# Opening loads split over two queues and in smaller parts, eight tiny products placed between larger ones, and fewer dummy products at the start

## What was changed

The first half of the tokens comes in three transfers (a quarter, a quarter, a half of the width) that ScalarE issues before its table load; SyncE keeps the second half. The first weight piece comes in two halves, one for each feature tile, and is rounded and subtracted in halves: the first ahead of the tokens, the second behind them. Group 0 takes its two matmuls with the high part of the tokens before it waits for their low part (`first_product`). `WARM` goes from 14 to 11. The eight turns of the step sizes move from ahead of group 12 to between the triples of groups 12 and 13, one behind each triple. Some semaphores are shared.

```diff
-WARM = 14
+WARM = 11
+X_PARTS = ((0, 0, 1), (0, 1, 2), (0, 2, 4), (1, 0, 2), (1, 2, 4))
...
+    def load_xT(engine, i):
+        half, first, stop = X_PARTS[i]
+        at, cols = slice(first, stop), slice(half * HALF, (half + 1) * HALF)
+        engine.dma_start(x_f[:, at, cols], t["xT"][:, at, cols]).then_inc(S[f"xT_in{i}"], 16)
...  # SyncE
+            def load_w0(f):
+                at = slice(f * KD * P, (f + 1) * KD * P)
+                sp.dma_start(raw[0][:, at], t["w_in"][0][:, at]).then_inc(S["raw_in0" if f else "w0_in"], 16)
             sp.dma_start(ln1[:, :], t["ln1"]).then_inc(S["ln1_in"], 16)
-            load_win(0)
-            for i in range(2):
-                load_xT(0, i)
+            load_w0(0)
+            load_w0(1)
             load_win(1)
             load_x(0)
             load_x(1)
-            for i in range(2):
-                load_xT(1, i)
+            for i in range(3, 5):
+                load_xT(sp, i)
...  # ScalarE
+            for i in range(3):
+                load_xT(act, i)
             act.preload_act_table(ACT.Silu)
-            hi_win(0)
+            hi_w0(0)
...
             for k in range(KD):
                 x_hi(0, k)
+            hi_w0(1)
             hi_win(1)
...  # VectorE
-            lo_win(0)
+            lo_w0(0)
             dve.wait_ge(S["ln1_in"], 16)
             for k in range(KD):
                 x_lo(0, k)
+            lo_w0(1)
             lo_win(1)
...  # TensorE
+            def first_product(k):
+                out, w_hi, w_lo, at = bank[P1_BANKS[0]][:, :], up_hi[0][:, 0, k, :], up_lo[0][:, 0, k, :], slice(0, HALF)
+                pe.wait_ge(S["x1_hi"], k + 2)
+                pe.matmul(out, w_hi, xT_hi[:, k, at], start=k == 0, stop=False)
+                if k == 0:
+                    pe.wait_ge(S["x1_lo"], 1)
+                pe.matmul(out, w_lo, xT_hi[:, k, at], start=False, stop=False)
+                pe.wait_ge(S["x1_lo"], k + 2)
+                return pe.matmul(out, w_hi, xT_lo[:, k, at], start=False, stop=k == KD - 1)
...
+            def turn_thin(cols, tile):
+                half, at = tile // 4, tile % 4 * P
+                return pe.matmul(bank[6][:, tile * cols:(tile + 1) * cols], xn[half][0:2 * cols, at:at + P],
+                                 fold[cols][0:2 * cols, :], start=True, stop=True)
...
             pe.wait_ge(S["dtT_done"], 2)
-            thin_turn(NH, "dt_mm")
-            for g in range(12, 20):
+            for g in range(12, 14):
+                for k in range(KD):
+                    p1_group(g, k)
+                    ins = turn_thin(NH, KD * (g - 12) + k)
+            ins.then_inc(S["dt_mm"], 1)
+            for g in range(14, 20):
                 p1_group(g)
```

More of the change, by code:

```diff
@@ L359, in build_program @@
     bank = [nc.alloc_psum_tensor(f"bank{i}", [P, 512], F32) for i in range(8)]
-    names = """small_in ln1_in xT_in0 xT_in1 xT_in2 xT_in3 x1_hi x1_lo r1_done diag_done r1_mm r1_row x_in0 x_in1 x_in2 x_in3 lat_in wv_in gains_in
+    names = """small_in ln1_in w0_in xT_in0 xT_in1 xT_in2 xT_in3 xT_in4 x1_hi x1_lo r1_done diag_done r1_mm r1_row x_in0 x_in1 x_in2 x_in3 values_in gains_in
         raw_in0 raw_in1 raw_in2 raw_in3 w_hi0 w_hi1 w_hi2 w_hi3 w_lo0 w_lo1 w_lo2 w_lo3 wp_first wp_added0 wp_added1 wv_hi wv_lo wps_hi wps_lo
-        consts pads small_split dve_step pool_step
+        consts small_split dve_step pool_step
         xn_done tr_mm xT_hi_done xT_lo_done
@@ L431, in raw_load @@
                 sp.dma_start(dst, src).then_inc(S[f"raw_in{slot}"], 16)
+            def load_w0(f):
+                at = slice(f * KD * P, (f + 1) * KD * P)
+                sp.dma_start(raw[0][:, at], t["w_in"][0][:, at]).then_inc(S["raw_in0" if f else "w0_in"], 16)
             def load_win(piece):
+                if piece == 2:
+                    sp.wait_ge(S["x1_lo"], 1)
                 raw_load(piece % 2, piece // 2, raw[piece % 2][:, :], t["w_in"][piece])
@@ L442, in load_gain @@
                 sp.dma_start(gain[:, :], t["gains"][i:i + 1, :].to_broadcast([P, D])).then_inc(S["gains_in"], 16)
-            def load_xT(half, pair):
-                at, cols = slice(2 * pair, 2 * pair + 2), slice(half * HALF, (half + 1) * HALF)
-                sp.dma_start(x_f[:, at, cols], t["xT"][:, at, cols]).then_inc(S[f"xT_in{2 * half + pair}"], 16)
             sp.dma_start(ln1[:, :], t["ln1"]).then_inc(S["ln1_in"], 16)
-            load_win(0)
-            for i in range(2):
-                load_xT(0, i)
+            load_w0(0)
+            load_w0(1)
             load_win(1)
@@ L468, in _ @@
             load_gain(2, beta)
-            sp.dma_start(wv[:, :, :], t["wv"]).then_inc(S["wv_in"], 16)
+            sp.dma_start(wv[:, :, :], t["wv"]).then_inc(S["values_in"], 16)
             load_win(4)
@@ L493, in _ @@
                     sp.wait_ge(S["m7_mm"], len(units))
-                    sp.dma_start(ex[:, :, 0:2 * P], t["expert"]).then_inc(S["lat_in"], 16)
-                    sp.dma_start(ex[:, :, 2 * P:], t["fc2"]).then_inc(S["lat_in"], 16)
+                    sp.dma_start(ex[:, :, 0:2 * P], t["expert"]).then_inc(S["values_in"], 16)
+                    sp.dma_start(ex[:, :, 2 * P:], t["fc2"]).then_inc(S["values_in"], 16)
                 if b.moe:
@@ L534, in _ @@
             pool.tensor_scalar(below[:, :], after[:, :].bitcast(F32), MASKED, None, ALU.mult).then_inc(S["consts"], 1)
-            pool.memset(xBC[:, :, 0:TAPS - 1], 0.0).then_inc(S["pads"], 1)
+            pool.memset(xBC[:, :, 0:TAPS - 1], 0.0).then_inc(S["consts"], 1)
             for cols in (NH, 8):
@@ L776, in evac_hi, with hi_w0 @@
                 copy(xT_hi[:, :, tok(tile)], bank[bk][:, :].rearrange("p (k n) -> p k n", k=KD), "xT_hi_done")
+            def hi_w0(f):
+                at = slice(f * KD * P, (f + 1) * KD * P)
+                act.wait_ge(S["raw_in0" if f else "w0_in"], 16)
+                copy(up_hi[0][:, f, :, :], raw[0][:, at].rearrange("p (k n) -> p k n", k=KD), "w_hi0" if f else "x1_hi")
+            for i in range(3):
+                load_xT(act, i)
             act.preload_act_table(ACT.Silu)
-            hi_win(0)
+            hi_w0(0)
             def x_hi(half, k):
-                wait(act, f"xT_in{2 * half + k // 2}", 16)
+                wait(act, f"xT_in{3 + k // 2 if half else min(k, 2)}", 16)
                 at = slice(half * HALF, (half + 1) * HALF)
@@ L823, in top_wv @@
             def top_wv():
-                act.wait_ge(S["wv_in"], 16)
+                act.wait_ge(S["values_in"], 16)
                 for i in range(0, NKV, 2):
@@ L1075, in expert_up @@
                         normalize_half(pending, 1)
-                        act.wait_ge(S["lat_in"], 32)
+                        act.wait_ge(S["values_in"], 48)
                         copy(ex_hi[:, :, :], ex[:, :, :], "ex_hi")
@@ L1300, in x_lo @@
                 at = slice(half * HALF, (half + 1) * HALF)
-                dve.wait_ge(S["x1_hi"], KD * half + k + 1)
+                dve.wait_ge(S["x1_hi"], KD * half + k + 2)
                 dve.scalar_tensor_tensor(out=xT_lo[:, k, at], in0=x_f[:, k, at], scalar=ln1[:, k:k + 1],
@@ L1324, in evac_p1, with lo_w0 @@
                 dve.tensor_tensor(out, bank[P1_BANKS[g]][:, :], r_row[:, half, :], ALU.mult).then_inc(S["p1_done"], 1)
-            lo_win(0)
+            def lo_w0(f):
+                at = slice(f * KD * P, (f + 1) * KD * P)
+                dve.wait_ge(S["w_hi0" if f else "x1_hi"], 1)
+                dve.tensor_tensor(up_lo[0][:, f, :, :], raw[0][:, at].rearrange("p (k n) -> p k n", k=KD),
+                                  up_hi[0][:, f, :, :].bitcast(F32), ALU.subtract).then_inc(S["w_lo0" if f else "x1_lo"], 1)
+            lo_w0(0)
             dve.wait_ge(S["ln1_in"], 16)
@@ L1405, in _ @@
                 evac_p1(g)
-            dve.wait_ge(S["pads"], 1)
+            dve.wait_ge(S["consts"], 6)
             dve.wait_ge(S["p1_done"], 8)
@@ L1829, in turn_pair, with p1_group @@
                     ins.then_inc(S["tr_mm"], 1)
-            def p1_group(g):
+            def first_product(k):
[7 more added lines that the diff above has]
+                return pe.matmul(out, w_hi, xT_lo[:, k, at], start=False, stop=k == KD - 1)
+            def p1_group(g, only=None):
                 piece, half, f = P1[g]
                 s, at = piece % 2, slice(half * HALF, (half + 1) * HALF)
-                pe.wait_ge(S[f"w_lo{s}"], piece // 2 + 1)
+                if g:
+                    pe.wait_ge(S[f"w_lo{s}"], piece // 2 + 1)
                 former = [i for i in range(g) if P1_BANKS[i] == P1_BANKS[g]]
@@ L1838, in p1_group @@
                     wait(pe, "p1_done", former[-1] + 1)
-                for k in range(KD):
-                    if g in (0, 4):
-                        pe.wait_ge(S["x1_lo"], KD * half + k + 1)
+                for k in range(KD) if only is None else (only,):
+                    if g == 0:
+                        ins = first_product(k)
+                        continue
```

(19 more changed lines are left out.)

## The program it belongs to

```python
def mamba2(x, w_in, conv_w, conv_b, A_log, D, dt_bias, w_out):   # x is rmsnorm(hidden) * ln1_w
    zxbcdt = x @ w_in.T
    z, xs, Bs, Cs, dt = jnp.split(zxbcdt, ...)                   # dt: 4 columns, one per head
    ...
    xBC = silu(conv.transpose(0, 2, 1) + conv_b)
    dt = jax.nn.softplus(dt + dt_bias)
    A = -jnp.exp(A_log)
    a = (dt * A).reshape(B, c, Q, H).transpose(0, 1, 3, 2)
    ...
    return y @ w_out.T
h = res + mamba2(rmsnorm(hidden_states, ln1_w), ...)
h = h + (silu(h2 @ gate_w.T) * (h2 @ up_w.T)) @ down_w.T         # and three more sublayers
```

## Baseline

| what | value |
|---|---|
| time, median of 3 runs | 713.45 us |
| the profiled execution, its own time | 715.57 us |
| its span in the profile | 713.8 us |
| TensorE busy | 697.6 us (98%) |
| VectorE busy | 434.4 us (61%) |
| ScalarE busy | 313.5 us (44%) |
| GpSimd busy | 331.7 us (46%) |
| granted TensorE clock, mean of the span | 0.992 |
| share of TensorE in the chain that ended last | 87% |

### Its profile

The page is one execution under the profiler, slowest core; times in us unless marked ns, Lnnn a source line. Parts: engine busy times, 40 slices in busy tenths (PEclk is TensorE's granted clock), DMA queues, the critical chain, the costliest instruction groups (busy, mean ns, idle before and its releaser), DMA issues.

```text
span 713.8 us, 8627 instructions
## 1 busy us (share of the span) xinstructions
PE 697.6 (98%) x3136; PEld 563.0 (79%) x3136; DVE 434.4 (61%) x796; ACT 313.5 (44%) x520; POOL 331.7 (46%) x271
## 2 busy tenths in 40 slices
PE   8999999999999999999999999999999999999993
PEld 6688867778888888888888878888888887888882
DVE  6788947996795533434466498343446775353666
ACT  4466486643333533524535243351543446532022
POOL 1110279844888484783540396567444104625000
PEclk9999999999999999999999999999999999999997
DMA  9998001000101111201200201120122100200012
GB/s 318 376 243 200 1 16 74 1 1 29 60 30 59 45 60 35 99 30 60 88 30 1 70 21 41 61 89 30 29 66 68 30 1 31 83 35 1 0 41 78
DMA packets 17178, 46.99 MB, mean 66 GB/s; under 512 B 2289, under 2 KB 2545, under 8 KB 16113
## 3 DMA queue, kind: packets, MB, share of 16 engines
q1 hardware_dynamic: 16272, 40.16, 16.3%
q0 software_dynamic: 864, 6.29, 4.2%
HBM read 44.35 MB, written 2.10 MB: 65 GB/s over the span
## 4 chain that ended last, share of the span: by engine, by line
PE 87%; DVE 8%; issue 2%; DMA 1%; ACT 1%; POOL 0%; SPq 0%; ACTq 0%; DVEq 0%
PE bank L1806 27%; PE bank L1808 27%; PE bank L1807 26%; PE bank L1828 2%; DVE rest L1590 1%; DVE wd_lo L1561 1%; DMA x_f<-in_xT 1%; PE bank L1923 1%; DVE xs_lo L1620 1%; PE bank L1949 1%; PE bank L1947 1%; DVE hT L1552 1%; PE bank L1864 1%; PE bank L1857 1%; PE bank L1856 1%
## 5 line engine op out<-in xcount | busy, mean ns | idle before, releaser
L1806 PE MATMUL bank<-xT_hi,up_hi 128*128 128x512 f32 x390 | 155.0, 397 | 2.6 <-DVE xT_lo L1302 1.8
L1808 PE MATMUL bank<-xT_hi,up_lo 128*128 128x512 f32 x390 | 152.7, 392 | 0.0
L1807 PE MATMUL bank<-xT_lo,up_hi 128*128 128x512 f32 x390 | 152.6, 391 | 0.0
L543 POOL TENSOR_TENSOR up_lo<-raw,up_hi 128x1024 fp32r<-128x1024 f32 (+1 forms) x35 | 75.4, 2161 | 138.0 <-ACT up_hi L741 138.0
L1806 PEld LDWEIGHTS bank<-xT_hi,up_hi 128*128 128x128 f32 x390 | 73.5, 188 | 21.1 <-DVE up_lo L1295 1.5
L1808 PEld LDWEIGHTS bank<-xT_hi,up_lo 128*128 128x128 f32 x390 | 73.6, 189 | 16.0
L1807 PEld LDWEIGHTS bank<-xT_lo,up_hi 128*128 128x128 f32 x390 | 73.7, 189 | 15.8 <-issue 0.5
L655 POOL TENSOR_TENSOR h_lo<-hT,h_hi 128x1024 fp32r<-128x1024 f32 (+3 forms) x38 | 67.5, 1803 | 26.1 <-ACT h_hi L741 26.1
L1806 PE MATMUL bank<-wd_hi,h_hi 128*128 128x512 f32 x200 | 78.4, 392 | 0.1
L1808 PE MATMUL bank<-wd_hi,h_lo 128*128 128x512 f32 x200 | 78.0, 390 | 0.0
L1807 PE MATMUL bank<-wd_lo,h_hi 128*128 128x512 f32 x200 | 78.0, 390 | 0.0
(11 more groups left out here) (257 smaller groups left out, 1498.8 us busy)
## 6 DMA issues: line engine op xcount, KB each, us to landing
raw<-in_up_M SPq DMA_DIRECT2D x14, 512.0 KB, 3.3
wps<-in_wp POOLq DMA_DIRECT2D x6, 1024.0 KB, 12.0
raw<-in_up_F SPq DMA_DIRECT2D x11, 512.0 KB, 3.3
raw<-in_down_M SPq DMA_DIRECT2D x6, 512.0 KB, 3.5
raw<-in_w_in SPq DMA_DIRECT2D x5, 512.0 KB, 8.6
raw<-in_down_F SPq DMA_DIRECT2D x5, 512.0 KB, 3.4
raw<-in_up_E SPq DMA_DIRECT2D x10, 256.0 KB, 2.7
x_f<-in_xT SPq DMA_DIRECT2D x4, 512.0 KB, 7.9
```

The lines of the kernel that those rows point to most:

```text
L543: pool.tensor_tensor(dst, src, hi.bitcast(F32), ALU.subtract).then_inc(S[f"w_lo{slot}"], 1)
L1806: pe.matmul(out, s_hi, m_hi, start=first, stop=False, skip_group_check=onto)
L1807: pe.matmul(out, s_hi, m_lo, start=False, stop=False, skip_group_check=onto)
L1808: return pe.matmul(out, s_lo, m_hi, start=False, stop=last, skip_group_check=onto)
```

## A guess before measuring

The prediction took TensorE, 98% busy, to bound the kernel; 713.45 us less 2.1 us (turns and clock) and 0.5 us (opening) gave 710.85 us, predicted as 710.9 us, range 709.4 to 712.8.

## Measured

About level: a run takes 0.46% more time than it did.

The change made the kernel slower: 718.45 us (median of 7 runs, 717.12 to 719.88) against 713.92 us for the kernel before beside it (median of 7, 713.18 to 715.87), a ratio of 1.0046 with a 95% interval of 1.0030 to 1.0061. In a second set of runs, 12 of the change and 35 of the kernel before, the medians were 718.31 and 715.05 us and the ratio 1.0038 (1.0024 to 1.0053). The forecast was 710.9 us.

A forecast was written before the change was run, and what follows sets the result against it.

The forecast's parts named there:

- the 0.4 us on the turns: Step-size turns placed singly between triples of 128x512: part of their weight loads should hide, saving 0.4 of 1.87 us.
- the 0.5 us on the opening: Smaller term, at the opening: group 1 some 0.15 us sooner against the landing, last token part about 0.4 us earlier.
- the 1.7 us on the clock: Right behind the row of turns the clock falls to 0.66, then 0.53; spread turns should avoid this, saving about 1.7 us.
- their 1.87 us: Time the step-size turns in a row take of the chain that ended last, in the profile before.
- 713.45 us: Starting time from which the prediction subtracted its 2.1 us and 0.5 us.
- expected 0.4 us earlier: Opening: last token part, which the chain awaited until 8.52 us, to land only about 0.4 us earlier with two queues.
- The 0.15 us forecast to be won behind the landing: Opening: group 1 starts only some 0.15 us sooner against the landing, as the second weight half is subtracted behind the low parts.
- the shared bandwidth: Opening: two queues share the same bandwidth, so the last token part was expected only about 0.4 us earlier.
- The other side that the prediction named: Opening idles TensorE some two us, clock falls for 1.7 us, turns cost 1.87 us or more: about 714.3 us; slower 0.04.
- VectorE's later start on the step sizes: VectorE took up the turns at 53.56 us before; with them ending after group 13, little should be lost.
- the forecast 54 us: Time at about which the spread turns were expected to end, after group 13.
- TensorE's time does reach the end: TensorE, 98% busy with 87% of the last chain: what it saves in the first sublayer should reach the end.

## Review

### Why the prediction was wrong

The forecast was 710.9 us, 3 us faster; the kernel became 718.45 us, slower by 0.46% (0.30 to 0.61). The main cause is that the eight small turns of the step sizes (products of 8x128 with 8x4) cost TensorE twice as much when they are spread, one behind each triple of large products: 4.1 us in place of 2.1. Of the forecast's three gains, the 0.4 us on the turns became a loss of 2.0 us, the 0.5 us on the opening a loss of some 0.8 us, and the 1.7 us on the clock came back in part or not at all. In executions in which the clock does not fall, by their mean granted clock, the spread turns alone made the kernel 2.0 us slower (716.08 against 714.10 us), and the whole change 2.9 us (716.80 against 713.93, three executions); the other 0.9 us fits the 0.8 us by which TensorE is late behind the opening.

**The price of the turns had the wrong sign.** The prediction took 0.4 of their 1.87 us off, because part of the weight loads would hide behind large products. In the traces eight turns in a row cost 2.06 us, four in a row 1.17 and a lone one 0.51. That is 0.29 us for each interruption and 0.22 for each turn. The load for an ordinary product starts 0.22 us ahead of it, while the one before it still runs; the load for a turn, and that for the product right behind a turn, start only with their own product. So each lone turn puts its own loads and the next product's bare on the path, where a row does the latter once. Why these loads are not taken ahead, no run shows. With two rows of four in place of eight lone turns the ratio to the kernel before fell to 1.0018, from 1.0038 to 1.0046. The profile before had the hint: the first product behind the row took 0.33 us to the next, not 0.23, and a turn in the row counts as two instructions of about 0.117 us. By the Trainium skill ("TensorE: Matmul & The Clock Gate", "LDWEIGHTS (loading the stationary operand)") a load's time goes by the columns loaded and not by the rows; an estimate by its formula is 107 ns for 128 columns. The spacing of 117 ns here, for a stationary operand of only 8 rows, is near that, while the traces give a single load of 128 rows 0.19 us.

**The fall of the clock was counted as if every execution had it.** Behind the row of turns the clock fell to half in the profiled execution, and the 1.7 us were read rightly from that one trace; with the turns spread or in fours that place showed no fall in any trace. But of 82 executions of the kernel before in two later sets of runs, by their mean granted clock, 28 had no fall, 43 one and 11 two. The forecast took the 1.7 us off 713.45 us, a time that lies among those without a fall (713.1 to 714.5 in most), while the execution with the fall took 715.57. With the turns alone spread, 4 of 12 executions had one. So the clock gave back about half a fall per execution, less than a us, not 1.7. And in the whole change it gave back nothing: 14 falls in 12 executions, against 24 in 35 for the kernel before beside it. In the first set of runs none of the seven executions of the change was without one (mean clock 0.988 to 0.993), and the change was 4.5 us slower there, 3.3 in the second set. The falls came elsewhere: behind the untouched row of turns for the logits, near 627 us, four of the six traces with lone turns have one, and none of the four with turns in rows; others came in the opening. The Trainium skill ("TensorE: Matmul & The Clock Gate", "Part 1: The HAM clock gate") says that one and the same kernel is seen with different numbers of slow matmuls at its start from run to run. The executions here show the like for falls in the middle of a kernel.

**The opening lost time where 0.5 us was forecast to be won.** The last token part was expected 0.4 us earlier and landed 0.9 us later (9.44 against 8.52 us; 8.96 to 10.32 in the other traces with two queues, 8.32 to 8.82 in the other traces with the old opening). The 0.15 us forecast to be won behind the landing were about right: the projection's group 1 started only 0.66 us later and took 0.1 us more to its second product. The last product of group 11, ahead of the turns, started at 47.91 us against 47.08, 0.83 us later, so nothing was given back in between. The prediction had named the shared bandwidth and still let the last part come sooner. The Trainium skill ("DMA: Bandwidth & Descriptors", "Issuing engines are not separate DMA queues") says that transfers started by several engines run on the same DMA engines and interleave, so that only issue time is saved. The trace does not contradict that: up to 9 us the DMA engines moved 2.34 MB with two queues, 1.05 of them on ScalarE's queue, the tokens', against 2.27 MB in all before the change. So not less was moved, and the rest went to weights and rows, most of which group 0 does not use. But with all first parts on one queue, the tokens right behind the first weight half, the last token part landed at 9.85 us, with 1.97 MB moved up to 9 us. How much is due to the second queue and how much to the smaller parts stays open.

**The other side that the prediction named came about by another way.** It said that TensorE would do the first two slices early, idle some two us for the third, and lose its clock in the opening by that, for 714.3 us. Three of the six traces with eleven products of ones and the new opening do have a fall there, but in each it began before TensorE waited for the third slice, and with all first parts on one queue TensorE waited 2.68 us for that slice without a fall. What came ahead of these falls was an idle time between the products of ones and the first product of group 0: 1.54, 1.66 and 2.25 us in these three traces, 0 to 1.44 us in the seven others. Whether the fewer ones bring this about is not shown. With fourteen ones the average fell from 718.08 to 717.35 us, but the intervals overlap, only one trace has fourteen ones with the new opening, and the time for eleven (4.1 to 5.1 us) and for fourteen (4.8 to 5.6 us) overlaps too. The 714.3 us were also too low because the spread turns were priced at little more than a row.

**What was right.** Little was lost by VectorE's later start on the step sizes, though the turns ended well after the forecast 54 us: VectorE took them up at 57.73 us after a wait of 3.24 us, but with the step sizes taken up behind the next two evacuations the executions without a fall were only 0.3 us faster (716.51 against 716.80, four and three executions). And TensorE's time does reach the end: 2.0 us on it were 2.0 us of the kernel.

### What to carry to other kernels

Tiny products among large ones are paid by the interruption as well as by the piece, so keep them in a row unless a trace shows that the weight load behind them hides; a row of eight cost here what four lone ones do. Before a change is made to remove a fall of the clock, count in how many executions it is there, since a single trace shows one draw, and look for other places to which it can move. Before a first load is split over queues, ask what else will then share the transfer time. Here the first weight half landed sooner than the whole piece did (3.95 against 4.67 us) only on one queue, and later (5.73) on two. What counts is the part that ends the wait.

### What the runs showed of the hardware that was not expected

The same program on the same core took 713.1 to 714.5 us in most executions whose clock did not fall and 714.6 to 716.7 us in those with one fall, and which it is changes from one execution to the next. All three traces with the eight step-size turns in one row have a fall right behind it (granted clock 0.50 to 0.53), though that row lasted 1.9 us with no idle time in the trace, so a TensorE that counts as busy can still lose its clock; behind the like row for the logits four of ten traces have one. In the opening the clock fell in three traces, after 1.54, 1.66 and 2.25 us of idle time ahead of the first product; a later idle time of 2.68 us, in another trace, was followed by no fall. With the opening in smaller parts on one queue, the first weight half landed 1.8 us sooner than on two queues (3.95 against 5.73 us), but the last token part no sooner (9.85 us, against 8.96 to 10.32).
